# A Mamba and mixture-of-experts block: scatters move by a step beside an accumulating store, and the last chunk's projection gets banks of its own

### What does this kernel compute?

```python
def _selective_scan(u, delta, A, Bm, Cm, D):
    deltaA = jnp.exp(jnp.einsum('bld,dn->bldn', delta, A))
    dBu = delta[..., None] * Bm[:, :, None, :] * u[..., None]
    def step(state, inp):
        dA_t, dBu_t, C_t = inp
        state = dA_t * state + dBu_t
        y_t = jnp.einsum('bdn,bn->bd', state, C_t)
        return (state, y_t)
    ...
    return y + u * D
...
    y = y * jax.nn.silu(res)
    return y @ W_out                                   # the Mamba branch
...
    scores = jax.nn.softmax(logits, axis=-1)
    topk_w, topk_idx = jax.lax.top_k(scores, TOPK)
    ...
    a = jax.nn.gelu(g, approximate=False) * xh * geglu_mult[:, None, :]
    yexp = jnp.einsum('etf,edf->etd', a, fc2_w) + fc2_b[:, None, :]
    y = jnp.einsum('etd,te->td', yexp, comb)
...
    x = x + _L0_attn_ref(xn, ...) + _L0_ffn_ref(xn, ...)
```

### What was edited?

Two things are changed.

In the loop over steps, a tile's two scatters stood at fixed steps, the first one step behind the step in which Mamba's rows are added, where there is such a step. Now both of that tile's scatters come one step later; all other tiles' scatters keep their steps. The counts that the accumulating DMA and the scatters wait for follow the new steps.

At the end, the last chunk's projection no longer uses the bank `po`. Its halves go to the expert banks `fh[1]` and `fh[2]`: the bias and the first two of four channel blocks run ahead, before the last two `state_sum`s, and the other two blocks after the last transposes. ScalarE copies each half out, and each half goes out in an accumulating DMA of its own. The last step's `read_out` moves from GpSimd to VectorE, behind the last scan.

```diff
+        def scatter_step(i, t):
+            s = FIRST + PERIOD * i + 6
+            return s + t + (mamba_rows_at(s - 1) is not None)
+
+        scatters = {scatter_step(i, t): (i, t) for i in range(SLOT_TILES) for t in range(NST)}
+
+        def scattered(q):
+            return sum(scatter_step(i, NST - 1) < q for i in range(SLOT_TILES))
...
+            def end_rows(half, tiles):
+                if tiles[0] == 0:
+                    if half == 0:
+                        pe.wait_ge(s_mg, SLOT_TILES)
+                    else:
+                        pe.wait_ge(s_ma, SLOT_TILES)
+                    pe.wait_ge(s_sv, after("back", NC - 1, 1))
+                else:
+                    pe.wait_ge(s_sv, after("back", NC - 1, 3))
+                for t in range(2):
+                    tok = (half * 2 + t) * P
+                    rows = fh[1 + half][:, t * DM:(t + 1) * DM]
+                    if tiles[0] == 0:
+                        pe.matmul(rows, combT[:, tok:tok + P], b2[:, :], start=(t == 0), stop=False,
+                                  skip_group_check=True)
+                    for d in tiles:
+                        mm = pe.matmul(rows, gated[:, d, tok:tok + P], wout[:, d, :], start=False,
+                                       stop=(d == ND - 1), skip_group_check=True)
+                if tiles[0]:
+                    mm.then_inc(s_end, 1)
...
+            end_rows(0, (0, 1))
             state_sum(NQ - 2)
+            end_rows(1, (0, 1))
             state_sum(NQ - 1)
...
             turn_back(NC - 1, 2)
             turn_back(NC - 1, 3)
             for half in range(2):
-                out_project(NC - 1, half, 0)
-                out_project(NC - 1, half, 1)
+                end_rows(half, (2, 3))
...
-            take_out(NC - 1, 0)
-            take_out(NC - 1, 1)
+            for half in range(2):
+                sa.wait_ge(s_end, half + 1)
+                sa.wait_ge(s_pst, (NC - 1) * 16)
+                sa.activation(xa[:, 1, 2 * half:2 * half + 2, :], fh[1 + half][:, :].rearrange("p (t d) -> p t d", d=DM),
+                              ACT.Copy).then_inc(s_last, 1)
...
-                    at_least(gp, s_pst, mamba_rows_added(FIRST + PERIOD * i + 6) * 16)
+                    at_least(gp, s_pst, mamba_rows_added(scatter_step(i, 0)) * 16)
...
-                read_out(q)
+                if q + 1 < NQ:
+                    read_out(q)
                 if scatter_at(q) is not None:
                     spread(*scatter_at(q))
-                if tile_at(q, 6) is not None:
-                    scatter(tile_at(q, 6), 0)
-                elif tile_at(q, 7) is not None:
-                    scatter(tile_at(q, 7), 1)
+                if q in scatters:
+                    scatter(*scatters[q])
                 if mamba_rows_at(q) is not None:
-                    add_mamba_rows(mamba_rows_at(q), max(0, (q - FIRST - 7) // PERIOD + 1))
+                    add_mamba_rows(mamba_rows_at(q), scattered(q))
...
-            add_mamba_rows(NC - 1, SLOT_TILES)
-            gp.wait_ge(s_pst, NC * 16)
+            for half in range(2):
+                gp.wait_ge(s_last, half + 1)
+                if half == 0:
+                    for i in range(2):
+                        gp.wait_ge(s_mys[i], (SLOT_TILES + 1 - i) // 2 * NST * 16)
+                gp.dma_start(outc[NC - 1][:, 2 * half:2 * half + 2, :], xa[:, 1, 2 * half:2 * half + 2, :],
+                             accum_op=ALU.add).then_inc(s_pst, 16)
+            gp.wait_ge(s_pst, (NC + 1) * 16)
...
                 scan(q, 0)
                 scan(q, 1)
+                if q + 1 == NQ:
+                    dv.wait_ge(s_C[q // 2 % 2], (q // 4 + 1) * 16)
+                    dv.wait_ge(s_h, 2 * NQ)
+                    dv.wait_ge(s_ns, q - 2)
+                    dv.tensor_tensor(hC[q % 3], h[q % 3], Cb[q // 2 % 2], ALU.mult).then_inc(s_hCl, 1)
```

More of the change, by code:

```diff
@@ L208, in mamba_moe_block @@
         s_pst = sem("mamba_rows_added")
+        s_end = sem("last_rows_projected")
+        s_last = sem("last_rows_copied")
         s_xsh = sem("xnT_loaded_for_shared")
@@ L239, in mamba_moe_block @@
         s_hC = sem("hC_ready")
+        s_hCl = sem("last_hC_ready")
         s_ns = sem("y_accumulated")
@@ L277, in mamba_moe_block @@
             side += [("dt", c + 1, 1)] * (c < NC - 1)
-        side += [("back", NC - 1, 2), ("back", NC - 1, 3), ("out", NC - 1, 0), ("out", NC - 1, 1)]
+        side += [("back", NC - 1, 2), ("back", NC - 1, 3)]
         before = {job: i for i, job in enumerate(side)}
@@ L314, in scatter_at, with mamba_rows_at, mamba_rows_added @@
             return (u // (4 * TOPK), u % (4 * TOPK) // 4, u % 4, half) if 0 <= u < 8 * TOPK else None
+        def mamba_rows_at(q):
+            c, r = q // 32 - 1, q % 32
+            if c < 0 or r not in (9, 10, 11) or (q - FIRST) % PERIOD != 2:
+                return None
+            return c
+        def mamba_rows_added(q):
+            return sum(mamba_rows_at(s) is not None for s in range(min(q, NQ)))
+        def scatter_step(i, t):
[4 more added lines that the diff above has]
+            return sum(scatter_step(i, NST - 1) < q for i in range(SLOT_TILES))
         def by_tile(t):
@@ L634, in state_sum @@
                     skip_term(q)
-                pe.wait_ge(s_hC, q + 1)
+                if q + 1 < NQ:
+                    pe.wait_ge(s_hC, q + 1)
+                else:
+                    pe.wait_ge(s_hCl, 1)
                 for i in range(NS):
@@ L724, in _ @@
                     expert_out(tile_at(s, 4))
-                if tile_at(s, 2) is not None:
-                    expert_up(tile_at(s, 2))
             turn_back(NC - 1, 2)
@@ L1051, in read_out @@
                 at_least(gp, s_ns, q - 2)
-                if q + 1 < NQ:
-                    gp.wait_ge(s_dBu, 2 * q + 4)
+                gp.wait_ge(s_dBu, 2 * q + 4)
                 gp.tensor_tensor(hC[q % 3], h[q % 3], Cb[k % 2], ALU.mult).then_inc(s_hC, 1)
@@ L1067, in scatter @@
                                       compute_op=ALU.add).then_inc(s_mys[i % 2], 16)
[L1069 to L1078, removed]
             def add_mamba_rows(c, tiles_scattered):
@@ L1088, in _ @@
                 gp.wait_ge(s_h, 2 * q + 2)
-                read_out(q)
+                if q + 1 < NQ:
+                    read_out(q)
                 if scatter_at(q) is not None:
                     spread(*scatter_at(q))
-                if tile_at(q, 6) is not None:
-                    scatter(tile_at(q, 6), 0)
-                elif tile_at(q, 7) is not None:
-                    scatter(tile_at(q, 7), 1)
+                if q in scatters:
+                    scatter(*scatters[q])
                 if mamba_rows_at(q) is not None:
-                    add_mamba_rows(mamba_rows_at(q), max(0, (q - FIRST - 7) // PERIOD + 1))
[L1098 to L1102, removed]
-            add_mamba_rows(NC - 1, SLOT_TILES)
-            gp.wait_ge(s_pst, NC * 16)
+                    add_mamba_rows(mamba_rows_at(q), scattered(q))
+            for q in range(NQ, scatter_step(SLOT_TILES - 1, NST - 1) + 1):
+                if q in scatters:
+                    scatter(*scatters[q])
+            for half in range(2):
[6 more added lines that the diff above has]
+            gp.wait_ge(s_pst, (NC + 1) * 16)
         @block.vector
```

### Where does the old version spend its time?

How to read it: one execution, slowest core, us unless ns; L and a number is a source line. 1 busy time by engine, 2 the same in 40 slices (tenths; PEclk the granted TensorE clock), 3 DMA queues, 4 the chain that set the end, 5 groups by cost and what they waited for, 6 DMA issues and landing times. The chain is left out here.

```text
span 1376.5 us, 19796 instructions
## 1 busy us (share of the span) xinstructions
PE 1149.6 (84%) x5740; PEld 872.3 (63%) x5740; DVE 1292.9 (94%) x1664; ACT 983.4 (71%) x1810; POOL 971.5 (71%) x511
## 2 busy tenths in 40 slices
PE   2927999799997989799789969799888988896875
PEld 2604665466665767587667757677667766685763
DVE  7599999989999999999999999999999999999991
ACT  1526566356564889888788878888898888886870
POOL 0204789889875577776878768787777768876884
PEclk9958999899999999999899999999999999898998
DMA  9794546666564577677677667778676767767751
GB/s 336 277 409 175 162 154 216 235 206 187 178 215 139 197 193 224 209 224 188 189 209 225 204 178 216 204 209 213 195 219 204 223 170 225 205 197 196 208 166 16
DMA packets 124490, 281.91 MB, mean 205 GB/s; under 512 B 16912, under 2 KB 66208, under 8 KB 124256
## 3 DMA queue, kind: packets, MB, share of 16 engines
q1 hardware_dynamic: 94240, 231.63, 52.6%
q0 software_dynamic: 29280, 45.88, 14.2%
q10 hardware_dynamic: 864, 3.15, 0.6%
HBM read 222.69 MB, written 61.57 MB: 207 GB/s over the span
## 5 line engine op out<-in xcount | busy, mean ns | idle before, releaser
L1054 POOL TENSOR_TENSOR scanbuf<-scanbuf,spreadbuf 128x1024 f32<-128x1024 f32 x256 | 643.1, 2517 | 239.9 <-DVE y L1136 233.5
L1146 DVE TENSOR_TENSOR_SCAN scanbuf<-scanbuf,state,y 128x512 f32<-128x512 f32 x384 | 468.3, 1258 | 0.0
L830 ACT ACTIVATE scanbuf<-region,am 128x512 f32<-128x512 f32 x512 | 340.2, 715 | 107.9 <-DVE scanbuf L1146 61.3
L1136 DVE TENSOR_TENSOR y<-region,spreadbuf 128x512 f32<-128x512 f32 x512 | 380.1, 785 | 0.0
L638 PE MATMUL y<-ident,scanbuf 128*128 128x128 f32 x2048 | 282.5, 283 | 88.1 <-POOL scanbuf L1054 87.6
L638 PEld LDWEIGHTS y<-ident,scanbuf 128*128 128x128 f32 x2048 | 243.6, 146 | 138.0 <-POOL scanbuf L1054 114.1
L597 PE MATMUL fh<-moebuf,wp 128*128 128x256 f32 x992 | 252.2, 400 | 26.9 <-ACT moebuf L842 23.9
L1065 POOL DMA_INDIRECT out<-moebuf,iy x124 | 230.0, 1855 | 59.7 <-DMA out<-xa 26.1
L597 PEld LDWEIGHTS fh<-moebuf,wp 128*128 128x128 f32 x992 | 191.5, 200 | 78.5 <-ACT moebuf L842 33.3
L1146 DVE TENSOR_TENSOR_SCAN scanbuf<-scanbuf,y 128x512 f32<-128x512 f32 x128 | 148.4, 1197 | 0.3 <-ACT scanbuf L830 0.3
L1043 POOL DMA_INDIRECT slot_inputs<-moebuf,slot x96 | 111.9, 1166 | 22.8 <-issue 22.8
(11 more groups left out here) (136 smaller groups left out, 1423.8 us busy)
## 6 DMA issues: line engine op xcount, KB each, us to landing
spreadbuf<-bc_rows SPq DMA_DIRECT2D x256, 512.0 KB, 4.7
wp<-in_packs SPq DMA_DIRECT2D x62, 514.0 KB, 5.5
moebuf<-slot_inputs SPq DMA_DIRECT2D x62, 258.0 KB, 5.2
wp<-in_packs SPq DMA_DIRECT2D x62, 257.0 KB, 4.9
slot_inputs<-gatedbuf POOLq DMA_DIRECT2D x17, 903.0 KB, 23.3
region<-in_x SPq DMA_DIRECT2D x4, 1024.0 KB, 9.5
xn_rows<-region SPq DMA_DIRECT2D x8, 512.0 KB, 5.1
xa<-in_x SPq DMA_DIRECT2D x8, 512.0 KB, 6.7
```

Source lines behind the costliest of these rows:

```text
L830: e = sa.activation(dA[q % DAR][:, i, :], delta[:, d, :], ACT.Exp, scale=am[:, at:at + 1])
L1054: gp.tensor_tensor(hC[q % 3], h[q % 3], Cb[k % 2], ALU.mult).then_inc(s_hC, 1)
L1136: dv.tensor_tensor(dBu[i][:, :], du[:, d, :], Bb[k % 2][:, i, :], ALU.mult).then_inc(s_dBu, 1)
L1146: dv.tensor_tensor_scan(h[q % 3][:, i, :], dA[q % DAR][:, i, :], dBu[i][:, :], 0.0 if first else state[:, at:at + 1], ALU.mult, ALU.add).t ...
```

### What were the times without the change?

| | before |
|---|---|
| time, median of three | 1377.06 us |
| the profiled execution: its time, its span | 1378.49 us, 1376.5 us |
| VectorE (DVE) busy | 1292.9 us, 94% |
| TensorE (PE) busy | 1149.6 us, 84% |
| ScalarE (ACT) busy | 983.4 us, 71% |
| GpSimd (POOL) busy | 971.5 us, 71% |
| `read_out` (L1054) | 256 times, mean 2517 ns; 239.9 us idle before them, 233.5 of it until VectorE's `drive` |
| `scatter` (L1065) | 124 times, mean 1855 ns; 59.7 us idle before them |
| `drive` (L1136) | 512 times, mean 785 ns |
| accumulating DMA of Mamba's rows (L1085) | 8 times, 1366 to 1436 ns each to issue |

### What was predicted before the run?

The prediction took VectorE to set the loop's pace and a chain from last tile to last DMA to bound the end. From 1377.1 us it took 5 for the end and 6 for the loop: 1366 us, range 1359 to 1373.

### Did it help?

Run time went down by 1.4%.

The kernel after takes 1356.88 us, the median of four runs (1356.2 to 1365.04), against 1378.01 us before (1376.5 to 1379.13): a ratio of 0.9861, with a 95% interval of 0.9822 to 0.99. The median of before now counts a fourth run, of 1379.13 us.

What follows compares the result with a forecast made beforehand.

Steps and rivals of the forecast that it cites:

- What bounds the kernel: Whole kernel: VectorE, 94% busy, sets the loop's pace; the end is a chain of last tile, transposes, projection, last DMA.
- The mechanism of the loop: Loop, where Mamba's rows are added: GpSimd stalls 6.42 us, its delayed work pushes against VectorE, products take 4.42 us, usually 1.29.
- The size of the loop's term: Loop: each of four places gives back about 1.5 us of VectorE's lost 3 to 4, 6 us in all, range 0 to 12.
- The next tile finds one step less: Loop, tile after a moved one: one step less for its predecessor's scatter to land, perhaps a 2 us wait.
- Hides most of a stall, some 1.5 us staying: Loop, scatters behind Mamba's rows: one step more, about 4.9 us, hides most of a stall, some 1.5 us staying.
- The end, 5 us less: End: early halves leave less projection, scatters bound it, two last DMA halves from about 1361.7 end near 1371.5, 5 us less.
- The way to slower: Moved scatters stall the next tile as long at six places, two landings in sequence: loop costs 3 us, 1380 us; slower 0.02.

### Why was the prediction wrong?

The main cause of the gain: before, GpSimd stood still for 5.9 to 7.1 us at four places of the loop, and for 3.2 us at a fifth, between the issue of the DMA that adds Mamba's rows and its landing. It came back late and ran its multiplies into VectorE's products, which set the pace of the loop. Moving the scatters, which wait for that landing, by one step let GpSimd do one more multiply in that time. With this part alone the kernel took 1363.6 us against 1378.6, 15 us of the 20.

**What bounds the kernel: right.** VectorE sets the pace of the loop. But the page's "idle 0.0" before VectorE's products hid the loss: a product that is held shows as busy. In the stretch of the scans, the instructions of VectorE (scans left out) that took over 0.3 us more than the median of their line exceed it by 67.8 us in all before (60 instructions) and by 51.9 us after (55). That difference of 15.9 us accounts for the loop's 15.2, for VectorE's idle time there stayed, 25.6 and 25.7 us.

**The mechanism of the loop: right.** The prediction said that the delayed work pushes against VectorE, 4.42 us for a pair of products that usually takes 1.29. In the single records one product takes 3.82 us and ends 0.56 us after GpSimd's multiply has ended (1124.70 us), though the program has it wait on none of GpSimd's semaphores. The same holds for the others: 55 of the 60 held instructions end 0.56 us after a multiply of GpSimd. The Trainium skill, "SBUF — State Buffer", section "Who interferes with whom", says that a VectorE instruction with two SBUF inputs contends with a GpSimd instruction that reads SBUF. The traces agree: the products (both inputs in SBUF) are held for up to 3.1 us, and none ran its whole time beside a multiply, while the 228 scans that did, which have one of their two large inputs in PSUM, took 1.25 us in the median, as they do alone. In six of the 60, the four products of 3.8 us among them, VectorE's record begins first, by 0.1 to 0.3 us, so who comes first in the records does not tell who is held.

Three other kernels bear on the mechanism. With Mamba's rows of all chunks but the last added to a tensor of their own, so that nothing had to wait, the kernel took 1351.3 us (those rows are missing from its output; some 6 us of this gain lie ahead of the first scan and are unexplained). With a pause of GpSimd of 7.5 to 7.6 us put back at three places there, by a plain wait on VectorE, it took 1366.6 us and the slow steps came back, 4.1 to 4.2 us each. So GpSimd's standing still is the cause, not the DMA itself. With one multiply of the kernel before, three steps behind each of these DMAs, made to wait until the products were through, the kernel took 1380.6 us against 1378.6, nothing gained. The collision went at three places, 10.2 us, but the backlog came out one and two steps later, 7.9 us, and where there had been no such collision the edit cost 2.2 us at each of two places.

**The size of the loop's term: the step that failed.** The prediction let each of four places give back "about 1.5 us of VectorE's lost 3 to 4", 6 us in all. For taking less than half of what was lost it named only the 1.5 us of stall that stay and a possible wait of the next tile. Three of the four places gave back 3.7 to 3.9 us each, and the fourth, where the late multiplies met VectorE more than once (steps 237 to 240), 5.95 us: 17.4 us. Another 2.1 us came from a fifth stall, of 3.15 us, which the view of waits puts down to VectorE and the prediction did not count. That is 19.5 us; 3.4 us are lost to the next scatter's wait, 2.9 us at one step that varies between the kernels, and smaller gains elsewhere bring it to 15.2. What stays of the stall cost nothing where it was short: with 0.98 us of idle time left the step takes 5.66 us, and with no wait at all 5.65. There the multiply begins just behind VectorE's products and ends before the next pair.

**The next tile finds one step less, "perhaps a 2 us wait": seen, at three scatters.** Of the moved tiles' second scatters two took 7.4 us to land, and the next tile's first scatter waited 1.9 us for the landing (GpSimd idle 2.8 and 2.9 us); the steps take 1.3 us more each. A third wait, 1.0 us with 2.0 us idle, lies three tiles behind a moved one, and its step takes 0.9 us more. The kernel with the moved scatters alone shows all three, and no kernel without them shows any at these steps. The two that follow a moved tile directly lie where the DMA of Mamba's rows lands after 6.1 to 6.4 us, and not at the four long stalls; there moving the scatters gained 2.1 us at the one (the fifth stall) and 0.8 at the other.

**Hides most of a stall, some 1.5 us staying: right in most places.** 26.1 us of idle time in four waits became 0.8, 1.6, 1.0 and 3.0 us before the same scatters. The 10.9 us that the prediction gave for the DMA's landing run to the next scatter's start; it landed after 10.0. At the last place (the rows of chunk 6, where steps are shorter, without the next chunk's convolution) 3.0 us stay and one pair of products still takes 4.01 us.

**The end, 5 us less: right in sum, in part by luck.** The stretch behind the last scan fell from 31.3 to 26.1 us. The path was as described: the second early half delays the last tile (by 2.0 us against the last scan, 1.7 had been forecast), the last scatter's landing bounds the end, and the last DMA is issued 5.9 us sooner after the last scan and takes 0.7 us more, in two halves. But 2.0 of the 5.2 us come with TensorE's clock, of which the prediction says nothing. Around the last scan it was granted 0.50 (1.2 GHz) before and 1.00 (2.4 GHz) after. With the end alone changed it was 0.50 as before, the last tile came 4.2 us later instead of 2.0, and the stretch took 28.05 us, 3.2 us less than before. Over all its runs the end alone gave 4.4 us (1374.2 against 1378.6 us), with an interval of 1 to 8 us.

**The way to slower** (stalls as long as before at the next tile, at all six places, and two landings in a row) did not occur.

### What carries over to other kernels?

A short wait of GpSimd costs nothing while its late work still fits between VectorE's two-input SBUF instructions; beyond that the price is that of the collisions. Here 1.0 us of idle time cost nothing, 2.9 us cost 1.3, 3.2 us cost 2.1, 5.9 to 6.7 us cost 3.7 to 3.9, and 7.5 to 7.6 us cost 4.1 to 4.2; at one more place, with shorter steps and more than one collision, going from 7.1 to 3.0 us gave back 5.95. So the gain of shortening a stall is not its share of the stall; count the collisions that vanish. Look for single instructions far above their line's median, and do not trust "idle 0.0". Where a wait is put down to an engine that had long been done, look for a DMA's landing. The cheap cure is to put another piece of the stalled engine's work between a DMA and what must wait for its landing; what is moved then has less time before its own successor. Putting a multiply off behind the stall only moved the loss.

### What did the runs show of the hardware?

- An accumulating DMA of 512 KB from SBUF took a median of 9.3 us from issue to landing, up to 10.4 us, among the loop's other traffic, where plain stores of the same size took 3.4 to 6.5 us in the median, by group. To a tensor of its own the median was 8.7 us, and it was issued in 0.96 us instead of 1.37.
- The granted clock of TensorE around the last scan differed between two kernels with the same instructions there. With the end alone it fell from 1.00 to 0.50 (2.4 to 1.2 GHz) 1.7 us before the last scan ended and stayed so for 6.8 us; the kernel after had a low stretch of 3.4 us that began 14.6 us before the end of the last scan, and 1.00 from then on. From 11.3 to 5.3 us before the last scan's end TensorE was busy 5.13 us in the one and 5.68 us in the other. The end took 2.0 us longer at the low level. What decides it was not tried.
- A product of VectorE with two SBUF inputs, 0.69 us alone, took up to 3.85 us beside a multiply of GpSimd and ended 0.56 us after it. Casts of 128x2 elements, with one input and 0.15 us alone, were held too, in one case for 3.29 us, and ended 0.04 us after the multiply.
- The last step's multiply of 128x1024 elements took 1.86 us on VectorE, where GpSimd takes 2.35 us in the median. GpSimd's took 2.95 us where its record begins before that of a scatter's issue has ended (60 of 256), and 2.35 us otherwise, also beside VectorE's scans.
